# A selective-scan layer with a routed FFN on one core: B, C and the state laid over 128 partitions, upper half zero

## The chip, the cores and the metric

One core of a Trainium2 chip runs the whole kernel in one launch. The metric is the device time of the launch in microseconds. The kernel before took 214.27 us (median of 3 runs: 214.48, 214.27 and 211.29). The profiled execution, from which all rows below come, took 211.06 us, of which 209.0 us lie between its first and its last instruction.

## The reference, cut to what matters

The input is 2048 tokens of 128 channels. A LayerNorm and a Mamba-2 block come first, then a LayerNorm and a top-1 routed FFN (8 experts, 160 places each) with an overflow FFN for the tokens that find no place. Both add to a residual stream. In the Mamba-2 block each token has a B and a C vector of N = 64 numbers and x of 4 heads by 64. In the reference the scan is

```
Y_diag = einsum('bcln,bcsn,bhcls,bcshp->bclhp', Cq, Bq, Lmat, X)
states = einsum('bcln,bhcl,bclhp->bchpn', Bq, decay_states, X)
state(c+1) = exp(A_cum of chunk c) * state(c) + states(c)
Y_off  = einsum('bcln,bchpn,bhcl->bclhp', Cq, state, exp(A_cum))
```

The kernel cuts the 2048 tokens into 16 chunks of 128 and carries a state of 64 by 256 numbers (N by head and channel) from chunk to chunk.

## The kernel before, in words

The program is written by hand: each engine has its own list of instructions, in the order of the text, and semaphores join them. No planner is involved. Names below are those of the functions and tiles; lines are those of the profile.

Up to about 60 us all tokens go through LayerNorm, the input projection, the convolution and the sums of decay. GpSimd (POOL) makes constants first (L387 to L426), then waits for the first projected channels to multiply the first taps (`first_taps`, L436). SyncE issues the transfers. For each chunk it loads B and C transposed into `bcT` (L321) and B by token into `btok` (L322).

Then comes the scan, 16 chunks c in 8 pairs i. Pairs 0 to 2 and 7 are written out, pairs 3 to 6 are a loop. For a chunk TensorE (PE) runs `front(c)`: the scores B·C (L936, stationary `bcT`, 64 partitions by 128 columns, 128 columns moving), the state increment (L937, stationary `btok`, 128 by 64, 256 columns moving) and the readout C·state (L941, stationary `bcT`, 64 by 128, 256 columns moving). Each float32 product is two weight loads and two matmuls in the trace. `front(c)` waits for the chunk's loads, for `xw` (POOL L486) and for the state of the chunk before (VectorE, `carry_state`, L1320). Later PE turns the gated output (`turn_yg`, L959), multiplies scores with inputs (`diag`, L949) and projects (`project`, L968). ScalarE (ACT) scales the readout (L688), makes the decay (L680), squares (`junk`, L700) and takes the transposes out (`ygT`, L705). VectorE (DVE) masks scores (`cb`, L1308), mixes (`m_t`, L1329), sums, gates (`yg`) and adds the residual. POOL makes `xw`, `xdt`, `dxs` (L486, L493, L494), the two norm factors (`msq` L498, `rms` L503, and L508 to L516) and issues the indirect stores of routed tokens (`scatter`, L534). One pair behind, the same engines run the second LayerNorm, the router and the overflow FFN (L975 to L1026). In pairs 0 and 1 the gate projections z of groups 1 to 3 (`z_proj`, L873, on PE; `gate`, L616, on ACT) are interleaved.

After the scan the slots are loaded back, the experts run (PE L1112 and L1126) and POOL adds their rows to the output (L586).

Of the kernel before, what the change touches and what calls it, by code (L numbers as in the profile page):

```python
# [24 lines left out]
P = 128  # L25
T = 2048
D = 128
NT = T // P
DI = 256
H = 4  # L30
HD = DI // H
N = 64
# [38 lines left out]
ALU = mybir.AluOpType  # L71
# [4 lines left out]
def build(nc, x, sheet, in_w, out_w, router_w, ow1, ow2, w1, w2, out):  # L76
    with ExitStack() as ctx:
        def sb(name, shape, dt=F32):
            return ctx.enter_context(nc.sbuf_tensor(name, shape, dt))

        def sem(name):
            return ctx.enter_context(nc.semaphore(name))


        bc_dram = nc.dram_tensor("bc_dram", [P, T], F32, kind="Internal").ap()
# [35 lines left out]
        xs_all = sb("xs_all", [P, NT, DI + N])  # L121
        dt_all = sb("dt_all", [P, NT * H])
        a_all = sb("a_all", [P, NT * H])
        ex_all = sb("ex_all", [P, 3, NT * H])
# [14 lines left out]
        late = sb("late", [P, 2 * H * P + FB * 2 * P])  # L139
        acc = (sb("acc", [P, NB, GW]), late[:, 0:NB * GW].rearrange("p (m t) -> p m t", m=NB))  # L140
        cv = sb("cv", [P, NB, GW])
        sp = sb("sp", [P, 20, NT * H])
        nA = sb("nA", [P, 2, H])
        sums = sb("sums", [P, 3, NT * H])
        ncs_all = sb("ncs_all", [P, NT * H])
        csT = sb("csT", [NT * H, P])


        bcT = sb("bcT", [N, 2, 2, P])
        btok = sb("btok", [P, 2, N])  # L150
        csb = sb("csb", [P, 2, H * P])
        xdt = sb("xdt", [P, 2, DI])
        xw = sb("xw", [P, 2, DI])
# [1 line left out]
        decay = late[:, 0:2 * H * P].rearrange("p (k n) -> p k n", k=2)  # L155
        cb = sb("cb", [P, 2, P])
        m_t = sb("m_t", [P, 2, H * P])
        state = sb("state", [N, DI])
        y_off = sb("y_off", [P, 2, DI])
        y_sum = sb("y_sum", [P, DI])  # L160
        y_skip = sb("y_skip", [P, 2, DI])
# [48 lines left out]
        bank = [ctx.enter_context(nc.psum_tensor(f"bank{i}", [P, 512], F32)) for i in range(8)]  # L210
# [3 lines left out]
        x_in = [sem(f"x_in{g}") for g in range(G)]  # L214
        w_in = sem("w_in")
        const0, consts, filled = sem("const0"), sem("consts"), sem("filled")
        zeroed, consts_v = sem("zeroed"), sem("consts_v")

        rx_ready, tap0_step, tap01_ready, ncs_ready = sem("rx_ready"), sem("tap0_step"), sem("tap01_ready"), sem("ncs_ready")
        st1_ready, mv1_ready, v1_ready, r1_ready, s1_ready, xn_ready, xs1_ready, xx_ready, tap0_ready = (  # L220
# [12 lines left out]
        bc_in = [sem("bc_in0"), sem("bc_in1")]  # L233
# [3 lines left out]
        cbst_done, off_done, decay_ready, cb_ready, state_ready, m_ready = (  # L237
            sem("cbst_done"), sem("off_done"), sem("decay_ready"), sem("cb_ready"),
            sem("state_ready"), sem("m_ready"))
# [44 lines left out]
        @block.sync  # L284
        def _(sp_q):
            x_t = x.rearrange("(t p) d -> p t d", p=P)
            out_t = out.rearrange("(t p) d -> p t d", p=P)
            rows_t = slots_dram.rearrange("(t p) r -> p t r", p=P)
            sp_q.dma_start(x_all[:, 0:GT, :], x_t[:, 0:GT, :]).then_inc(x_in[0], 16)
            sp_q.dma_start(par[:, :], sheet).then_inc(par_in, 16)  # L290
            sp_q.dma_start(win[:, :], in_w).then_inc(win_in, 16)
            for g in range(1, G):
                sp_q.dma_start(x_all[:, g * GT:(g + 1) * GT, :], x_t[:, g * GT:(g + 1) * GT, :]).then_inc(x_in[g], 16)
            sp_q.dma_start(wout[:, :, :], out_w).then_inc(wout_in, 16)
            sp_q.dma_start(wrt[:, :], router_w).then_inc(ffn_in, 16)
            sp_q.dma_start(wo1[:, :], ow1).then_inc(ffn_in, 16)
            sp_q.dma_start(wo2[:, :, :], ow2).then_inc(ffn_in, 16)

            sp_q.wait_ge(zeroed, 2)
            sp_q.dma_start(rows_t, fill[:, :, :]).then_inc(filled, 16)  # L300

            def store_bc(g):

                sp_q.wait_ge(cv_ready, g * NB + NB)
                sp_q.dma_start(bc_dram[:, g * GW:(g + 1) * GW], cv[:, 2, :]).then_inc(bc_stored, 16)

            def load_sums(c, k):
                sp_q.dma_start(csb[:, k, :], cs_dram[bass.ds(c * H, H), :].rearrange("h l -> (h l)").partition_broadcast(P))\
                    .then_inc(csb_in[k], 16)

            store_bc(0)
            store_bc(1)

            sp_q.wait_ge(csT_ready, 1)
            sp_q.dma_start(cs_dram, csT[:, :]).then_inc(cs_stored, 16)
            sp_q.wait_ge(cs_stored, 16)
            for k in range(2):
                load_sums(k, k)
            def load_chunk(c, k):

                sp_q.dma_start(bcT[:, k, :, :], bc_dram[:, bass.ts(c, P)].rearrange("(b n) t -> n b t", b=2)).then_inc(bc_in[k], 16)  # L321
                sp_q.dma_start(btok[:, k, :], xs_all[:, bass.ds(c, 1), DI:DI + N].rearrange("p a n -> p (a n)")).then_inc(bc_in[k], 16)  # L322


            store_bc(2)
            sp_q.wait_ge(bc_stored, 32)
            sp_q.wait_ge(xs_ready, GT)
            for k in range(2):
                load_chunk(k, k)
            store_bc(3)  # L330

            def ahead(c, k, chunk=True, sums=True):

                if chunk:

                    sp_q.wait_ge(off_done, c + 1)
                    load_chunk(c + 2, k)
                if sums:

                    sp_q.wait_ge(decay_ready, c + 2)  # L340
                    load_sums(c + 3, 1 - k)

            def store_pair(q, rows_of=outrow):
                sp_q.wait_ge(outrow_ready, q + 1)
                sp_q.dma_start(out_t[:, bass.ds(2 * q, 2), :], rows_of[:, :, :]).then_inc(stored, 16)

            sp_q.wait_ge(decay_ready, 1)
            load_sums(2, 0)

            def pair(i):  # L350
                late = isinstance(i, int) and i >= PAIRS - 2
                last = isinstance(i, int) and i >= PAIRS - 1
                for k in range(2):
                    ahead(2 * i + k, k, chunk=not last, sums=not (last or late and k == 1))
                    if k == 0 and begun(i - 2):
                        store_pair(i - 3)

                sp_q.dma_start(w1s[:, bass.ds(i, 1), :], w1[:, bass.ds(i, 1), :]).then_inc(w_in, 16)
                sp_q.dma_start(w2s[:, bass.ds(i, 1), :, :], w2[:, bass.ds(i, 1), :, :]).then_inc(w_in, 16)

            pair(0)

            sp_q.wait_ge(bc_stored, 16 * G)
            sp_q.wait_ge(xs_ready, NT)
            for i in range(1, 3):
                pair(i)
            with sp_q.Fori(3, PAIRS - 2) as i:
                pair(i)
            for i in range(PAIRS - 2, PAIRS):
                pair(i)  # L370
            store_pair(PAIRS - 3)


            sp_q.wait_ge(scattered, 32 * PAIRS)
            sp_q.wait_ge(filled, 16)
            for n in range(3):
                part = slice(4 * n, min(4 * n + 4, ST))
                sp_q.dma_start(rows[:, part, :], rows_t[:, part, :]).then_inc(rows_in[n], 16)
            store_pair(PAIRS - 2)
            store_pair(PAIRS - 1, outrow_last)  # L380
            sp_q.wait_ge(stored, 16 * PAIRS)
            sp_q.wait_ge(added, 16 * ST)
# [3 lines left out]
        def _(pool):  # L386
# [24 lines left out]
                               pattern=[[1, P]], channel_multiplier=-1).then_inc(consts, 1)  # L411
            ln1_factor(1, 3)
            pool.memset(state[:, :], 0.0).then_inc(consts, 1)
            pool.memset(eps[:, :], EPS).then_inc(consts, 1)
            pool.memset(none[:, :], 0).then_inc(consts, 1)
            pool.memset(eps_sum[:, :], EPS * DI).then_inc(consts, 1)
# [420 lines left out]
        def _(pe):  # L837
# [83 lines left out]
            pe.wait_ge(wout_in, 16)  # L921
            pe.wait_ge(consts_v, 3)
            pe.wait_ge(ffn_in, 48)


            y_bank = (bank[0], bank[2])

            def front(c, k, i):

                b_t, c_t = bcT[:, k, 0, :], bcT[:, k, 1, :]  # L930
                pe.wait_ge(bc_in[k], 32 * i + 32)
                pe.wait_ge(xw_ready, c + 1)
                if begun(c):

                    pe.wait_ge(state_ready, c)
                pe.matmul(bank[1][:, 0:P], b_t, c_t, start=True, stop=True)  # L936
                pe.matmul(bank[1][0:N, P:P + DI], btok[:, k, :], xw[:, k, :], start=True, stop=True).then_inc(cbst_done, 1)  # L937
                if begun(c - 1):

                    pe.wait_ge(y_step, 2 * c - 3)  # L940
                pe.matmul(y_bank[k][:, 0:DI], c_t, state[:, :], start=True, stop=True).then_inc(off_done, 1)  # L941
# [219 lines left out]
        def _(dve):  # L1161
# [148 lines left out]
            def carry_state(c, q=None):  # L1310
                if q is not None:

                    dve.wait_ge(st2_ready, 2 * q + 2)
                    if begun(q):
                        dve.wait_ge(nm2_ready, q)

                dve.wait_ge(off_done, c + 1)
                for h in range(H):
                    of_head = state[:, h * HD:(h + 1) * HD]
                    last = dve.scalar_tensor_tensor(out=of_head, in0=of_head, scalar=ex_all[0:N, 2, bass.ds(c * H + h, 1)],  # L1320
                                                    in1=bank[1][0:N, P + h * HD:P + (h + 1) * HD], op0=ALU.mult, op1=ALU.add)
                last.then_inc(state_ready, 1)

            def mix(c, k):
# [210 lines left out]
```

## Time and profile before

| | |
|---|---|
| runs, us | 214.48, 214.27, 211.29 (median 214.27) |
| profiled execution, us | 211.06 |
| its span, us | 209.0 |
| mean granted TensorE clock, of full speed | 0.901 |
| busy: PE, PEld, DVE, ACT, POOL, us | 162.4, 121.3, 142.2, 120.8, 137.1 |

PE is the matmuls, PEld the loads of stationary operands, which can lie beside matmuls. A busy PE is not PE at its peak, since ends of matmuls are modelled and records of neighbours overlap. Idle time in square brackets is that of the engine just before the instruction, followed by what ended it; "issue" is time in which the profile shows nothing to wait for. The granted clock is 1.00 at 2.4 GHz and 0.50 at 1.2 GHz.

### The profile page before, as it was taken

What the parts mean: (1) busy time and instruction counts of PE and PEld (TensorE: products, weight loads), DVE (VectorE), ACT (ScalarE), POOL (GpSimd) and SP (SyncE); (2) the same over time, 40 slices, a digit from 0 to 9 for tenths busy, and PEclk for the clock granted to TensorE, in tenths of its full rate; (3) what the DMA queues carried; (4) which work ended last, traced back from release to release, by engine and by line L of the source; (5) the groups of instructions that cost most, each with busy time, mean ns of one, the idle gap of its engine ahead of it and who ended that gap; (6) DMA issues with size and microseconds to landing.
All of it is one profiled execution on the core that took longest, in us unless ns stands there. A gap on an engine that the chain in (4) does not pass through costs nothing.

```text
span 209.0 us, 3749 instructions
## 1 busy us (share of the span) xinstructions
PE 162.4 (78%) x907; PEld 121.3 (58%) x907; DVE 142.2 (68%) x454; ACT 120.8 (58%) x334; POOL 137.1 (66%) x215
## 2 busy tenths in 40 slices
PE   0179972197538999599999999999999769699930
PEld 0146631053223666466877778777878558699820
DVE  2695799999954458288897888898987631544400
ACT  2047595428655469878878778778776342334310
POOL 2371689885968525375779798888976743036883
PEclk9999997559755579999999999999999988999996
DMA  5800050100611241612433525256040100503342
GB/s 140 271 2 0 28 149 0 50 3 9 188 50 50 84 155 45 178 40 69 158 119 108 166 70 174 76 184 180 18 121 22 36 8 21 160 3 30 35 38 25
DMA packets 19615, 17.04 MB, mean 82 GB/s; under 512 B 4062, under 2 KB 14444, under 8 KB 19601
## 3 DMA queue, kind: packets, MB, share of 16 engines
q1 hardware_dynamic: 17648, 15.56, 24.9%
q0 software_dynamic: 1952, 1.32, 4.7%
q8 instruction: 5, 0.08, 0.2%
q14 instruction: 10, 0.07, 0.1%
HBM read 12.24 MB, written 4.50 MB: 80 GB/s over the span
## 4 chain that ended last, share of the span: by engine, by line
POOL 27%; DVE 21%; PE 21%; issue 19%; DMA 5%; POOLq 2%; ACT 1%; SPq 1%; DVEq 0%; ACTq 0%
DVE late L1206 6%; POOL slots_dram L534 4%; DVE acc L1206 4%; PE bank L1112 4%; POOL xdt L493 3%; POOL xw L486 3%; POOL dxs L494 3%; POOL rs L514 3%; POOL rms L503 3%; PE bank L1126 3%; DMA x_all<-in_x 2%; POOL msq L498 2%; PE bank L864 2%; POOL out_rows L586 2%; PE bank L855 2%
## 5 line engine op out<-in xcount | busy, mean ns | idle before, releaser
L586 POOL DMA_INDIRECT out_rows<-raw,tok x10 | 15.6, 1556 | 9.6 <-ACT raw L821 6.8
L680 ACT ACTIVATE late<-csb,ncs_all 128x128 f32<-128x128 f32 x64 | 20.3, 400 | 0.0
L737 ACT ACTIVATE late<-bank,par 128x256 f32<-128x256 f32 x28 | 12.7, 473 | 12.0 <-PE bank L995 12.0
L534 POOL DMA_INDIRECT slots_dram<-rowS,sloti x14 | 14.6, 1041 | 5.9 <-issue 5.9
L688 ACT ACTIVATE y_off<-bank,ex_all 128x64 f32<-128x64 f32 x64 | 14.7, 317 | 5.7 <-PE bank L941 5.6
L885 PE MATMUL bank<-ident,cv 128*128 128x128 f32 x32 | 8.7, 361 | 12.0 <-ACT cv L628 7.5
L949 PE MATMUL bank<-xdt,m_t 128*128 128x64 f32 x128 | 17.3, 281 | 0.6 <-issue 0.6
L949 PEld LDWEIGHTS bank<-xdt,m_t 128*128 128x128 f32 x128 | 16.3, 200 | 1.7 <-issue 1.5
L498 POOL TENSOR_TENSOR msq<-ssq,eps_sum 128x1 f32<-128x1 f32 x16 | 5.0, 310 | 17.8 <-ACT junk L700 17.8
L995 PE MATMUL bank<-xfT,wo 128*128 128x256 f32 x56 | 15.4, 397 | 0.1
L1320 DVE SCALAR_TENSOR_TENSOR state<-state,ex_all,bank 64x64 f32<-64x64 f32 x64 | 13.5, 267 | 2.8 <-PE bank L941 2.8
L864 PE MATMUL bank<-xnT,win 128*128 128x512 f32 x24 | 15.4, 776 | 0.0
L1026 PE MATMUL bank<-wo,late 128*128 128x128 f32 x112 | 15.2, 290 | 0.0
L1026 PEld LDWEIGHTS bank<-wo,late 128*128 128x128 f32 x112 | 13.9, 200 | 0.1
L400 POOL TENSOR_TENSOR r<-v,mhalf 128x4 f32<-128x4 f32 x8 | 8.7, 1084 | 7.5 <-DVE v L1177 7.5
L603 ACT ACTIVATE raw<-bank 128x512 f32<-128x512 f32 x12 | 7.1, 591 | 11.0 <-PE bank L864 11.0
L1329 DVE SCALAR_TENSOR_TENSOR m_t<-late,cb 128x512 f32<-128x512 f32 x16 | 13.2, 828 | 0.0
L436 POOL TENSOR_TENSOR tap<-raw,par 128x512 f32<-128x512 f32 x4 | 5.7, 1434 | 10.6 <-DVE acc L1206 5.1
L885 PEld LDWEIGHTS bank<-ident,cv 128*128 128x128 f32 x32 | 3.9, 169 | 14.7 <-ACT cv L628 7.2
L848 PE MATMUL bank<-ident,xn 128*128 128x128 f32 x16 | 3.9, 390 | 10.9 <-DVE xn L1186 10.9
L486 POOL TENSOR_TENSOR xw<-xs_all,w_all 128x256 f32<-128x256 f32 (+1 forms) x16 | 10.7, 674 | 2.3 <-DVE w_all L1298 2.3
L494 POOL TENSOR_TENSOR dxs<-xs_all,dskip 128x256 f32<-128x256 f32 x16 | 12.2, 763 | 0.0
(176 smaller groups left out, 480.3 us busy)
## 6 DMA issues: line engine op xcount, KB each, us to landing
csb<-cs_dram SPq DMA_DIRECT2D x16, 256.0 KB, 3.5
w1s<-in_w SPq DMA_DIRECT2D x8, 256.0 KB, 3.6
w2s<-in_w SPq DMA_DIRECT2D x8, 256.0 KB, 4.0
x_all<-in_x SPq DMA_DIRECT2D x4, 256.0 KB, 5.0
bc_dram<-cv SPq DMA_DIRECT2D x4, 256.0 KB, 2.4
bcT<-bc_dram SPq DMA_DIRECT2D x16, 64.0 KB, 2.6
out_rows<-outrow SPq DMA_DIRECT2D x7, 128.0 KB
slots_dram<-fill SPq DMA_DIRECT2D x1, 645.0 KB, 5.5
```

What stands on the lines that cost most here:

```text
L486: pool.tensor_tensor(by_head(xw[:, k, :], HD), by_head(xs_of(c), HD), heads(w_all[:, bass.ds(c * H, H)], HD), ALU.mult).then_inc(xw_ready, 1)
L494: pool.tensor_tensor(dxs[:, k, :], xs_of(c), dskip[:, :], ALU.mult).then_inc(dxs_ready, 1)
L534: pool.indirect_dma_start(slots_dram, bass.IndirectOffsetOnAxis(ap=sloti[:, j:j + 1], axis=0), rowS[:, j, :], None, bounds_check=SLOTS - 1 ...
L586: pool.indirect_dma_start(out, bass.IndirectOffsetOnAxis(ap=tok[:, t:t + 1], axis=0), yrow[:, t, :], None, bounds_check=T - 1, oob_is_err= ...
L680: last = act.activation(decay[:, k, h * P:(h + 1) * P], csb[:, k, h * P:(h + 1) * P], ACT.Exp, bias=ncs_all[:, bass.ds(c * H + h, 1)])
L688: last = act.activation(y_off[:, k, h * HD:(h + 1) * HD], bank[2 * k][:, h * HD:(h + 1) * HD], ACT.Copy, scale=ex_all[:, 0, bass.ds(c * H ...
L864: pe.matmul(bank[1 + m][:, :], win[:, DI + m * P:DI + (m + 1) * P], xnT[:, g * GW:(g + 1) * GW], start=True, stop=True).then_inc(xbc_done, 1)
L949: last = pe.matmul(y_bank[k][:, DI + h * HD:DI + (h + 1) * HD], m_t[:, k, h * P:(h + 1) * P], xdt[:, k, h * HD:(h + 1) * HD], start=True, ...
L995: pe.matmul(bank[6 + b % 2][:, 0:2 * P], wo1[:, b * P:(b + 1) * P], xfT[:, :], start=True, stop=True).then_inc(hid_done, 1)
L1026: last = pe.matmul(to[:, j * D:(j + 1) * D], h[:, b, j * P:(j + 1) * P], wo2[:, b, :], start=(b == 0), stop=(b == FB - 1))
L1206: dve.scalar_tensor_tensor(out=to, in0=raw[:, m, g * GW + k:(g + 1) * GW + k], scalar=col(C_CONVW + m * TAPS + k), in1=before, op0=ALU.mul ...
L1320: last = dve.scalar_tensor_tensor(out=of_head, in0=of_head, scalar=ex_all[0:N, 2, bass.ds(c * H + h, 1)], in1=bank[1][0:N, P + h * HD:P + ...
```

## The change

The tiles `bcT`, `btok` and `state` are made over 128 partitions (or columns, for `btok`); their upper halves are zeroed once and never written by the loads, so that all three products of `front` are 128x128 stationary. `bcT` and `btok` are zeroed by two memsets on POOL, after `ln1_factor(1, 3)`; SyncE waits for them ahead of the first `load_chunk`, PE ahead of the first `front`, through a new semaphore `halves`. The state update runs on 128 partitions. A scratch tile `sp` loses four unused rows.

```
-        sp = sb("sp", [P, 20, NT * H])
+        sp = sb("sp", [P, 16, NT * H])
-        bcT = sb("bcT", [N, 2, 2, P])
-        btok = sb("btok", [P, 2, N])
+        bcT = sb("bcT", [P, 2, 2, P])
+        btok = sb("btok", [P, 2, P])
-        state = sb("state", [N, DI])
+        state = sb("state", [P, DI])
...
-                sp_q.dma_start(bcT[:, k, :, :], bc_dram[:, bass.ts(c, P)].rearrange("(b n) t -> n b t", b=2)).then_inc(bc_in[k], 16)
-                sp_q.dma_start(btok[:, k, :], xs_all[:, bass.ds(c, 1), DI:DI + N].rearrange("p a n -> p (a n)")).then_inc(bc_in[k], 16)
+                sp_q.dma_start(bcT[0:N, k, :, :], bc_dram[:, bass.ts(c, P)].rearrange("(b n) t -> n b t", b=2)).then_inc(bc_in[k], 16)
+                sp_q.dma_start(btok[:, k, 0:N], xs_all[:, bass.ds(c, 1), DI:DI + N].rearrange("p a n -> p (a n)")).then_inc(bc_in[k], 16)
             sp_q.wait_ge(bc_stored, 32)
+            sp_q.wait_ge(halves, 2)
...
             pool.memset(state[:, :], 0.0).then_inc(consts, 1)
+            pool.memset(bcT[:, :, :, :], 0.0).then_inc(halves, 1)
+            pool.memset(btok[:, :, :], 0.0).then_inc(halves, 1)
...
             pe.wait_ge(ffn_in, 48)
+            pe.wait_ge(halves, 2)
...
-                pe.matmul(bank[1][0:N, P:P + DI], btok[:, k, :], xw[:, k, :], start=True, stop=True).then_inc(cbst_done, 1)
+                pe.matmul(bank[1][:, P:P + DI], btok[:, k, :], xw[:, k, :], start=True, stop=True).then_inc(cbst_done, 1)
...
-                    last = dve.scalar_tensor_tensor(out=of_head, in0=of_head, scalar=ex_all[0:N, 2, bass.ds(c * H + h, 1)],
-                                                    in1=bank[1][0:N, P + h * HD:P + (h + 1) * HD], op0=ALU.mult, op1=ALU.add)
+                    last = dve.scalar_tensor_tensor(out=of_head, in0=of_head, scalar=ex_all[:, 2, bass.ds(c * H + h, 1)],
+                                                    in1=bank[1][:, P + h * HD:P + (h + 1) * HD], op0=ALU.mult, op1=ALU.add)
```

## Rows read from the trace of the kernel before

**Rows 1.** The page, part 4: shares of the chain that ended last.

```profile
POOL 27%; DVE 21%; PE 21%; issue 19%; DMA 5%; POOLq 2%; ACT 1%; SPq 1%; DVEq 0%; ACTq 0%
```

**Rows 2.** Stretches: us, PE, PEld, DVE, ACT, POOL busy (count), PEclk, DMA share, GB/s.

```profile
119.00:130.70 11.70, 11.70 (x80) 9.23 (x79) 10.25 (x42) 8.86 (x30) 10.08 (x19) 1.00 0.43 131
...
74.00:75.00 1.00, 1.00 (x4) 0.73 (x4) 0.81 (x2) 0.67 (x2) 0.00 (x0) 0.50 0.40 141
75.00:76.00 1.00, 1.00 (x5) 0.64 (x4) 0.00 (x0) 0.43 (x2) 0.00 (x0) 0.88 0.61 127
```

**Rows 3.** Waits of POOL and PEld, 107.4 to 142.4: total us, times, longest.

```profile
POOL slots_dram L534 <- issue: 3.1, 7, 0.6
POOL rms L503 <- POOL msq L498: 1.0, 6, 0.2
POOL rowS L528 <- issue: 0.6, 3, 0.2
...
PEld bank L936 <- POOL xw L486: 1.1, 3, 0.4
```

**Rows 4.** Timeline of PEld: start us, us, engine, line, tiles [idle before].

```profile
125.53 1.86 PEld L1026 LDWEIGHTS bank<-wo,late 128*128 128x128 f32 x16
127.51 0.29 PEld L936 LDWEIGHTS bank<-bcT 64*128 64x128 f32 x2
127.93 0.19 PEld L937 LDWEIGHTS bank<-xw,btok 128*64 128x64 f32 x2
128.50 0.29 PEld L941 LDWEIGHTS bank<-state,bcT 64*128 64x128 f32 x2 [0.39 <-issue]
129.13 0.20 PEld L959 LDWEIGHTS bank<-ident,yg 128*128 128x128 f32 x2 [0.33 <-issue]
129.30 0.97 PEld L949 LDWEIGHTS bank<-xdt,m_t 128*128 128x128 f32 x8
```

**Rows 5.** Timeline, one z projection in pair 1, clock 1.00.

```profile
82.42 1.60 PEld L873 LDWEIGHTS bank<-win,xnT 128*128 128x128 f32 x8
82.48 1.95 PE L873 MATMUL bank<-win,xnT 128*128 128x256 f32 x8
```

**Rows 6.** Timeline, `front(1)` and what follows it, clock 0.50.

```profile
68.07 0.50 PEld L936 LDWEIGHTS bank<-bcT 64*128 64x128 f32 x2 [1.72 <-issue]
...
69.83 0.50 PEld L941 LDWEIGHTS bank<-state,bcT 64*128 64x128 f32 x2 [0.76 <-issue]
...
70.98 1.78 PEld L949 LDWEIGHTS bank<-xdt,m_t 128*128 128x128 f32 x8 [0.65 <-issue]
...
72.74 3.19 PE L873 MATMUL bank<-win,xnT 128*128 128x256 f32 x8
```

**Rows 7.** Timeline, waits for PE and ACT in pairs 0 to 2.

```profile
77.95 0.38 ACT L705 ACTIVATE ygT<-bank 128x256 f32<-128x256 f32 x1 [0.99 <-PE bank L959]
...
89.66 0.19 POOL L498 TENSOR_TENSOR msq<-ssq,eps_sum 128x1 f32<-128x1 f32 x1 [4.16 <-ACT junk L700]
...
91.02 0.38 ACT L705 ACTIVATE ygT<-bank 128x256 f32<-128x256 f32 x1 [1.44 <-PE bank L959]
...
100.59 0.19 POOL L498 TENSOR_TENSOR msq<-ssq,eps_sum 128x1 f32<-128x1 f32 x1 [1.92 <-ACT junk L700]
```

**Rows 8.** The page, part 5: the state update.

```profile
L1320 DVE SCALAR_TENSOR_TENSOR state<-state,ex_all,bank 64x64 f32<-64x64 f32 x64 | 13.5, 267 | 2.8 <-PE bank L941 2.8
```

**Rows 9.** Timeline of POOL before the first taps.

```profile
14.36 0.30 POOL L413 MEMSET state<- 64x256 f32 x1
...
19.91 1.10 POOL L436 TENSOR_TENSOR tap<-raw,par 128x512 f32<-128x512 f32 x1 [4.59 <-ACT raw L603]
...
23.30 1.17 POOL L460 MEMSET fill<- 128x1290 f32 x1
```

**Rows 10.** Timeline, one looped pair: the same POOL instruction beside and without `m_t`.

```profile
120.66 1.09 DVE L1329 SCALAR_TENSOR_TENSOR m_t<-late,cb 128x512 f32<-128x512 f32 x1
...
121.17 0.62 POOL L498 TENSOR_TENSOR msq<-ssq,eps_sum 128x1 f32<-128x1 f32 x1
...
123.76 0.18 POOL L498 TENSOR_TENSOR msq<-ssq,eps_sum 128x1 f32<-128x1 f32 x1
```

More of the change, by code:

```diff
@@ L216, in build @@
         const0, consts, filled = sem("const0"), sem("consts"), sem("filled")
-        zeroed, consts_v = sem("zeroed"), sem("consts_v")
+        zeroed, consts_v, halves = sem("zeroed"), sem("consts_v"), sem("halves")
         rx_ready, tap0_step, tap01_ready, ncs_ready = sem("rx_ready"), sem("tap0_step"), sem("tap01_ready"), sem("ncs_ready")
```

## The prediction, made before the changed kernel was run

> **What bounds the kernel now.** I read the chain of waits first: POOL has the largest share, PE and DVE have a fifth each, so no one engine bounds the whole and the stage of the change, 64 to 152 us, must be read in pieces [rows 1]. By stretch, a looped pair (pairs 3 to 6) shows PE with no idle at all, but PE's records overlap; POOL is busy 10.08 of 11.70 us [rows 2]. The waits settle which of the two paces the loop. In three looped pairs POOL waits for no other engine: its 4.7 us of idle are its own issue (3.1 and 0.6) and its own `msq` (1.0). PE's weight loads do wait for POOL, 1.1 us in three pairs, always for `xw` [rows 3]. So in pairs 3 to 6 POOL paces and PE follows with some 0.4 us a pair to spare. Earlier it is the other way: POOL sits 4.16 us before one `msq` and 1.92 us before another, each ended by ACT's `junk`, and ACT's `ygT` waits 0.99 and 1.44 us for PE's transpose, which stands behind a `front` in PE's list [rows 7]. The last such POOL wait ends at 100.59. The window for a gain on PE is therefore from 64 to about 100 us: `front(0)` to `front(6)`.
>
> **What a change of stationary shape costs.** In the loop the load of L941 (64x128) starts only after 0.39 us of idle behind L937 (128x64), and L959 (128x128) after 0.33 us behind L941; between L959 and L949, both 128x128, there is none, although both carry semaphore waits [rows 4]. At half clock the gap before L941 is 0.76 us, twice as long [rows 6]. So the gap follows the engine's own work, not a semaphore: a load of another shape doesn't start while the matmuls before it run. One warm front, from L936's first load to L959's, takes 129.13 - 127.51 = 1.62 us [rows 4].
>
> Without shape changes I price it by neighbours that are all 128x128: 16 loads of L1026 in 1.86 us, 0.116 us for a pass of 128 columns [rows 4]; 8 passes of 256 columns in 1.60 us by the loads and 1.95 us by the matmuls, 0.20 to 0.244 each [rows 5]. Two passes of 128 and four of 256 are 2 x 0.116 + 4 x 0.20 to 0.244 = 1.03 to 1.21 us. The saving is 0.41 to 0.59 us for a warm front; I take 0.5, the middle. At the way in, L936's load starts 0.12 us after the last load of L1026 (125.53 + 1.86 = 127.39) [rows 4]; that is left out, since many fronts start from a wait anyway.
>
> Here a rule speaks against the change. L1026 has 16 loads and 16 matmuls of one and the same shape, and a new pass starts every 0.116 us, so that loads lie beside matmuls of the same rows [rows 4]; in L873 8 loads and 8 matmuls together take 1.95 us, the matmuls alone 8 x 0.20 [rows 5]. The Trainium skill (TensorE: Matmul & The Clock Gate, Packing small matmuls — row/col tiling) says that a weight load overlaps a running matmul only when the two use different row groups. By that rule three 128-row products would still load one after the other and the fronts would save nothing; I take the rows, and keep the rule as a rival.
>
> **The terms.** `front(0)`, at clock 0.50: only its two inner shape changes lie before the readout that ACT and DVE wait for. The inner changes are two of three, so two thirds of a cold front's saving. `front(1)`: 70.98 - 68.07 = 2.91 us from its first load to that of L949 [rows 6]; twice the warm estimate is 2.06 to 2.42, so it saves 0.49 to 0.85, I take 0.6. `front(0)` then saves 0.33 to 0.57, I take 0.4. Behind them stand `diag(0)` and the z projection, which began at 72.74 and ran 3.19 us [rows 6]; the granted clock went from 0.50 to 0.88 in the microsecond from 75 to 76, that is to full speed at about 75.24 [rows 2]. Arriving 1.0 us earlier, all eight passes run at the lower level: 8 x 0.40 to 0.488 = 3.2 to 3.9 us, which gives back 0 to 0.7, I take 0.3. `front(2)` (ahead of the transpose that `ygT` at 77.95 waits for) saves 0.5. `front(3)` is not counted: after 77.95 ACT works without a wait for PE until its z gates. `front(4)` (ahead of the transpose that ends the 1.44 us wait at 91.02 [rows 7]) saves 0.5. `front(5)` and `front(6)` end in front of transposes whose inputs or readers are later than they, so 0. Sum: 0.4 + 0.6 - 0.3 + 0.5 + 0.5 = 1.7 us; between ends 0.9 (0.33 + 0.49 - 0.7 + 2 x 0.41) and 2.6 (0.33's upper end 0.57 + 0.85 + 2 x 0.59).
>
> From 100.59 on POOL paces. PE saves about 1.0 us a pair there too, and waits that much longer for `xw`: 0 on the end. What is late next in the early pairs is ACT, which has the z gates between its decays there.
>
> **The smaller edits.** Two memsets on POOL: the nearest are 256 columns in 0.30 us and 1290 in 1.17 us; 512 and 256 columns are some 0.8 us together, between 0.6 and 1.5. Behind them POOL only has short constants and then 4.59 us of idle until the first channels come [rows 9]: nothing. Were that cover gone, all of it would be added ahead of the taps. The waits for `halves` on SyncE and PE come behind the convolution, whose first taps start at 19.91, the memsets at about 15 [rows 9]: nothing, though the chunk loads and the last `bc_dram` store stand behind SyncE's wait. The loads move the same bytes. The state update has 64 columns on 128 partitions in place of 64: 267 ns of one stays [rows 8]; all other DVE work runs on 128 partitions, and the ends are 0 and, were time to double with partitions, 4 x 0.27 us a chunk, which no row suggests. Nor does a smaller `sp` issue anything. The `btok` load grows from 0.19 to the 0.29 us that two loads of 128 columns take in L936 [rows 4], beside matmuls: 0; exposed it would be 0.1 us a chunk.
>
> **The forecast.** 211.06 - 1.7 = 209.4 us on the scale of the profiled execution. The runs lie 0.2, 3.2 and 3.4 us above that execution, with a median 3.2 above; no row shows why, and it isn't known on which side the runs of the changed kernel will fall. I place the number 1.1 us above the sum, at 210.5 us.
>
> **Rivals.** All on the profiled scale.
> - *The clock rises sooner.* Fronts without gaps leave PE less idle before 75 us. If full speed is there when the z projection starts, its passes take 1.95 us [rows 5] in place of 3.19 [rows 6]: 1.24 more, and the 0.3 is not given back: 1.7 + 0.3 + 1.24 = 3.2, 207.8 us. For it: the rise came in work without gaps. Against: PE is busy throughout from 74 to 75 us and still at 0.50 [rows 2], and had passes to run from 68 us on [rows 6].
> - *The loop gives too.* POOL's `msq` takes 0.62 us beside DVE's `m_t` and 0.18 us without it [rows 10]: the two hinder each other. If faster fronts move DVE's work off POOL's, two such encounters a pair, 0.44 us each, vanish in four pairs: 3.5 us more, 205.9. Against: DVE is tied to POOL by `rms` in each pair.
> - *Slower: more such encounters.* The same price the other way, in the same place: if DVE's two-input work slides onto two more POOL instructions in each of pairs 3 to 6, POOL loses 3.5 us, less the 1.7 gained: 212.9 us. It decides from 0.43 us a pair (1.7 / 4). For it: POOL has no idle to take it in [rows 3]. Against: as above.
> - *Loads don't overlap.* By this the fronts keep their 1.62 us and `btok` adds 0.1 us in the four counted fronts: 211.5 us. The 0.116 us of L1026 speaks against it. This is the rule of the Trainium skill named above (TensorE: Matmul & The Clock Gate, Packing small matmuls — row/col tiling); the trace does not agree.
>
> **Chances.** Forecast 0.52, clock 0.15, loop 0.10, slower 0.10, no overlap 0.13. The range goes from 206.8 (between the two better rivals) to 213.4 (the rivals near 212 and 213, and the sum with the 3.4 us of the upper runs, 212.8); the forecast's own is 208.5 to 212.8. About 2% is what a measurement of this kernel can tell from no change, since its runs differ by 1.5%. Faster by over 2% are the loop rival and, as the median before lies among the upper runs, a share of the forecast and the clock: 0.24. Slower by over 2% is the upper end of the slower rival: 0.06. The rest, 0.70, is within 2%.
>
> **What would show it.** Right: no idle of PEld before L941 and L959; 1.0 to 1.2 us from L936 to L959; the last POOL wait for `junk` ending near 98.9 in place of 100.59; looped pairs still near 11.7 us; PEld waiting some 1.4 us a pair for `xw`. Wrong: a front still at 1.6 us; a looped pair under 11 or over 12 us; the clock at 1.00 before 73 us.

## The result, and the profile after

The changed kernel took 209.41 us (median of 20 runs, 206.24 to 214.16), the kernel before 213.01 us on the same chips (median of 20 runs, 209.69 to 216.23). The ratio is 0.9877, with a 95% interval from 0.9846 to 0.9907: faster by 1.2%, which is within 2%. Ratios here are taken over the runs within 1.5% of each kernel's own fastest, medians over all runs. The profiled execution took 207.67 us with a span of 205.4 (before 211.06 and 209.0), at a mean granted clock of 0.895 (before 0.901).

**The front.** The timeline of the weight loads (PEld) in a looped pair of the changed kernel: start us, us, engine, line, tiles. L940, L941, L945, L963 and L953 are the lines that were L936, L937, L941, L959 and L949 in [rows 4].

```profile
123.72 0.30 PEld L940 LDWEIGHTS bank<-bcT 128*128 128x128 f32 x2
123.95 0.30 PEld L941 LDWEIGHTS bank<-xw,btok 128*128 128x128 f32 x2
124.28 0.41 PEld L945 LDWEIGHTS bank<-state,bcT 128*128 128x128 f32 x2
124.71 0.36 PEld L963 LDWEIGHTS bank<-ident,yg 128*128 128x128 f32 x2
```

The two idle gaps of 0.39 and 0.33 us in [rows 4] are gone. From the first load of the scores to that of the transpose it is 124.71 - 123.72 = 0.99 us in place of 1.62. Each load starts about as the one ahead of it ends (0.23, 0.33 and 0.43 us after that one's start), so the loads lie beside matmuls of the same 128 rows: in this trace PE's matmuls of the increment run from 124.06 to 124.66 us, and the readout's loads start at 124.28.

**The loop.** POOL's `xw`, one period apart, and the waits of POOL and of PEld in three looped pairs of the changed kernel (total us, times, longest), to be held against [rows 3].

```profile
116.89 0.72 POOL L489 TENSOR_TENSOR xw<-xs_all,w_all 128x256 f32 x1
...
128.52 0.72 POOL L489 TENSOR_TENSOR xw<-xs_all,w_all 128x256 f32 x1
```

```profile
POOL slots_dram L537 <- issue: 3.2, 7, 0.7
POOL rms L506 <- POOL msq L501: 1.0, 6, 0.2
...
```

```profile
PEld bank L940 <- POOL xw L489: 2.8, 3, 1.1
PEld bank L953 <- issue: 1.2, 2, 0.6
```

The period is 11.63 us, as before (11.64 and 11.63). POOL's waits are what they were. What PE saved in the loop it now waits: 2.8 us for `xw` (before 1.1), and 1.2 us ahead of `diag`.

**The early pairs.** POOL's waits for `junk` in pairs 0 to 2. First two of the kernel before that are not in [rows 7], then all five of the changed kernel (chunks 0 to 4).

```profile
77.03 0.19 POOL L498 TENSOR_TENSOR msq<-ssq,eps_sum 128x1 f32<-128x1 f32 x1 [6.48 <-ACT junk L700]
...
82.70 0.19 POOL L498 TENSOR_TENSOR msq<-ssq,eps_sum 128x1 f32<-128x1 f32 x1 [2.27 <-ACT junk L700]
```

```profile
74.06 0.19 POOL L501 TENSOR_TENSOR msq<-ssq,eps_sum 128x1 f32<-128x1 f32 x1 [3.54 <-ACT junk L703]
...
78.42 0.19 POOL L501 TENSOR_TENSOR msq<-ssq,eps_sum 128x1 f32<-128x1 f32 x1 [0.53 <-ACT junk L703]
85.87 0.19 POOL L501 TENSOR_TENSOR msq<-ssq,eps_sum 128x1 f32<-128x1 f32 x1 [4.65 <-ACT junk L703]
...
93.03 0.27 POOL L501 TENSOR_TENSOR msq<-ssq,eps_sum 128x1 f32<-128x1 f32 x1 [2.02 <-ACT junk L703]
97.29 0.19 POOL L501 TENSOR_TENSOR msq<-ssq,eps_sum 128x1 f32<-128x1 f32 x1 [2.05 <-ACT junk L703]
```

With the waits of [rows 7] at 89.66 and 100.59 (and 96.32 for chunk 3), the lead of the changed kernel is 2.97 us at chunk 0, 4.28 at chunk 1, 3.79 at chunk 2, 3.29 and 3.30 at chunks 3 and 4. At the last such wait of the scan (157.79, before 161.40) and at the end of the span it is 3.6. So the gain of this execution is made before chunk 2, some of it is lost again by chunk 3, and 0.3 us comes back by the end of the scan, 0.2 of it in the first looped pair (from its `xw` at 105.78 to the next at 109.36 it is 3.58 us, before 3.77).

**The clock** goes with this. Stretches of the changed kernel (us, busy PE, PEld, DVE, ACT, POOL, PEclk, DMA share, GB/s), and the z projection that follows `front(1)`:

```profile
66.00:67.00 1.00, 0.72 (x2) 0.01 (x1) 0.54 (x3) 0.25 (x2) 0.91 (x1) 0.71 0.01 2
67.00:68.00 1.00, 0.25 (x2) 0.28 (x3) 1.00 (x5) 0.68 (x4) 0.92 (x2) 1.00 0.00 0
...
84.00:85.00 1.00, 1.00 (x5) 0.82 (x5) 0.00 (x0) 0.24 (x2) 0.00 (x0) 0.50 0.43 164
```

```profile
69.80 1.95 PE L876 MATMUL bank<-win,xnT 128*128 128x256 f32 x8
```

The granted clock rose to full speed near 66.6 us, where before it rose at 75.24 [rows 2]. `front(1)` and the z projection ran at 2.4 GHz: 1.95 us in place of the 3.19 of [rows 6]. Then it fell: 0.50 from 83.6 to 87.1 us, after PE had stood 2.13 us for ACT's z gate ahead of 82.28. The kernel before has the same 2.13 us ahead of 86.56 and stayed at full speed. Was the gain, then, the clock's or the fronts'? That is what the experiments had to part.

### The profile page after: what moved, and what is told of

Read it like the earlier page. It is cut to its first block, busy times and chain, and to the rows that moved or that the text cites. A ratio compares the mean times of both kernels' runs of the same rounds, so it can differ in the third digit from the quotient of the medians.

```text
span 205.4 us, 3752 instructions
## 1 busy us (share of the span) xinstructions
PE 155.5 (76%) x907; PEld 125.0 (61%) x907; DVE 141.2 (69%) x454; ACT 119.6 (58%) x334; POOL 137.5 (67%) x217
## 3 DMA queue, kind: packets, MB, share of 16 engines
q0 software_dynamic: 1952, 1.32, 4.7%
## 4 chain that ended last, share of the span: by engine, by line
POOL 25%; PE 20%; DVE 20%; issue 17%; ACT 8%; DMA 5%; POOLq 2%; SPq 1%; DVEq 0%; ACTq 0%
DVE late L1210 6%; POOL slots_dram L537 4%; PE bank L867 4%; PE bank L1116 4%; DVE acc L1210 3%; POOL xw L489 3%; POOL rs L517 3%; PE bank L1130 3%; POOL xdt L496 3%; DMA x_all<-in_x 2%; POOL rms L506 2%; POOL dxs L497 2%; POOL out_rows L589 2%; POOL msq L501 2%; ACT late L683 2%
## 5 line engine op out<-in xcount | busy, mean ns | idle before, releaser
L953 PE MATMUL bank<-xdt,m_t 128*128 128x64 f32 x128 | 16.5, 272 | 1.7 <-issue 1.7
L953 PEld LDWEIGHTS bank<-xdt,m_t 128*128 128x128 f32 x128 | 15.5, 192 | 2.9 <-issue 2.6
L1324 DVE SCALAR_TENSOR_TENSOR state<-state,ex_all,bank 128x64 f32<-128x64 f32 x64 | 13.6, 275 | 1.4 <-PE bank L945 1.0
L1030 PEld LDWEIGHTS bank<-wo,late 128*128 128x128 f32 x112 | 14.4, 205 | 0.2
L1354 DVE SCALAR_TENSOR_TENSOR x_all<-bank,rms,x_all 128x128 f32<-128x128 f32 (+1 forms) x16 | 5.5, 346 | 10.6 <-PE bank L972 5.4
```

What stands on the lines that cost most here:

```text
L953: last = pe.matmul(y_bank[k][:, DI + h * HD:DI + (h + 1) * HD], m_t[:, k, h * P:(h + 1) * P], xdt[:, k, h * HD:(h + 1) * HD], start=True, ...
L1030: last = pe.matmul(to[:, j * D:(j + 1) * D], h[:, b, j * P:(j + 1) * P], wo2[:, b, :], start=(b == 0), stop=(b == FB - 1))
```

## The experiments

Two theories. **Direct**: a change of stationary shape costs PE a gap; without changes the fronts of the early pairs end sooner, about 1.7 us in all, and the loop gives nothing. **Clock**: PE's denser work brings full speed sooner, or holds it, and most of the gain is that. Against both stood the rival that the loop gives something too.

**What is paid for: rows, columns or changes?** `k_only` lays the contraction of the scores and the readout over 128 rows and leaves the increment at 64 columns; `m_only` does only the reverse.

```
k_only, against the changed kernel (the state update likewise on 64 partitions):
-                pe.matmul(bank[1][:, P:P + DI], btok[:, k, :], xw[:, k, :], ...
+                pe.matmul(bank[1][0:N, P:P + DI], btok[:, k, 0:N], xw[:, k, :], ...
m_only, against the changed kernel:
-                b_t, c_t = bcT[:, k, 0, :], bcT[:, k, 1, :]
+                b_t, c_t = bcT[0:N, k, 0, :], bcT[0:N, k, 1, :]
-                pe.matmul(y_bank[k][:, 0:DI], c_t, state[:, :], ...
+                pe.matmul(y_bank[k][:, 0:DI], c_t, state[0:N, :], ...
```

Expected of `k_only`:

> Only bcT and state lie over 128 partitions; btok stays 128x64, so two shape changes stand in each front (into and out of the increment) where before there were four. If the price is paid per change: a front of 1.25 to 1.4 us from its first load to that of the transpose behind it, with idle ahead of the readout and none ahead of the transpose; ratio 0.990 to 0.998. If only the 64 partitions cost: 1.0 to 1.1 us; if only the 64 columns: 1.5 to 1.6 us.

Expected of `m_only`:

> Only btok is padded to 128 columns; scores and readout stay 64x128, so the four shape changes of before all stand. If the price is paid per change: a front of 1.6 us as before, idle ahead of readout and transpose, ratio 0.997 to 1.003. If the 64 columns were the cost: 1.1 to 1.3 us and a ratio of 0.99.

A warm front of `k_only`, then one of `m_only`, in the timeline of PEld:

```profile
88.02 0.30 PEld L940 LDWEIGHTS bank<-bcT 128*128 128x128 f32 x2
88.44 0.19 PEld L941 LDWEIGHTS bank<-xw,btok 128*64 128x64 f32 x2
89.02 0.30 PEld L945 LDWEIGHTS bank<-state,bcT 128*128 128x128 f32 x2 [0.39 <-issue]
89.34 0.36 PEld L963 LDWEIGHTS bank<-ident,yg 128*128 128x128 f32 x2
```

```profile
88.14 0.29 PEld L940 LDWEIGHTS bank<-bcT 64*128 64x128 f32 x2
88.56 0.30 PEld L941 LDWEIGHTS bank<-xw,btok 128*128 128x128 f32 x2
89.19 0.29 PEld L945 LDWEIGHTS bank<-state,bcT 64*128 64x128 f32 x2 [0.33 <-issue]
89.81 0.20 PEld L963 LDWEIGHTS bank<-ident,yg 128*128 128x128 f32 x2 [0.33 <-issue]
```

`k_only` has two changes of shape (into the increment and out of it) and takes 89.34 - 88.02 = 1.32 us. `m_only` has four, as the kernel before, and takes 89.81 - 88.14 = 1.67 us, although its increment is full. The stretch measured starts at the first load of the scores, so the change on the way in lies ahead of it: of the four it holds three. None gives 0.99 us, two give 1.32, three give 1.62 to 1.67: 0.16 to 0.23 us a change. The idle gaps stand where the shape changes, and none stands between equal shapes. The Trainium skill (TensorEngine Tiling (Array Packing), Key Properties) says that a change of tiling mode, not of tile alone, drains the engine; the gaps of 0.33 and 0.39 us agree.

In time, `m_only` came to 212.59 us (ratio 0.9978, 0.9922 to 1.0035): nothing, as its fronts say. `k_only` came to 214.55, beside 213.32 of the kernel before on the same chip, although its fronts are shorter. Its four runs spread from 210.12 to 217.6, too far to tell a gain or a loss of 1%, so the time expected of it isn't shown. The run of 210.12 us had a mean granted clock of 0.892, the three longer ones 0.879, 0.867 and 0.869: the clock is in it again, though without traces of them the place isn't known. The trace of the run of 210.12, in which the clock rose at 74.3 us and not early, does show the gain: POOL's wait for `junk` of chunk 4 ended at 99.58 in place of 100.59, 0.85 us sooner when the start of the scan (63.09, before 63.25) is taken off. In `m_only`, read the same way, it ended 0.13 us later.

**Which chunks pay?** `early_new` uses the new shapes in `front(0)` to `front(6)`, `late_new` from `front(7)` on (there `full` is `early == False`); the rest keeps 64 rows and columns.

```
             def front(c, k, i):
-                b_t, c_t = bcT[:, k, 0, :], bcT[:, k, 1, :]
+                early = isinstance(c, int) and c <= 6
+                full = early == True
+                rows = slice(0, P if full else N)
+                b_t, c_t = bcT[rows, k, 0, :], bcT[rows, k, 1, :]
...
```

The increment, the readout and the state update use `rows` likewise.

Expected of `early_new`:

> 128x128 products in front(0) to front(6) alone, the old shapes from front(7) on (the zeroed tiles and the waits as in the changed kernel). If the whole gain lies ahead of the point where POOL paces: as the changed kernel, ratio to before 0.985 to 0.991 (measured for the changed kernel: 0.988), the fronts 0.99 us long before and 1.6 us after, looped pairs 11.6 us. Rival, that faster fronts in the loop give a part: clearly less than the changed kernel, 0.992 to 0.997.

Expected of `late_new`:

> The mirror image: old shapes in front(0) to front(6), 128x128 from front(7) on. If POOL paces the loop: no gain, ratio 0.997 to 1.003, looped pairs 11.6 us, and PE's weight loads waiting about 0.9 us a pair for xw where before it was 0.35. Rival, that the loop gives too: 0.990 to 0.996 and looped pairs of 11.3 us or less.

`early_new` took 209.81 us (ratio 0.9898, 0.9824 to 0.9971), the gain of the whole change. `late_new` took 214.19 us, the kernel before 214.74 in the same session: no gain. The ratio, 1.0112 (1.0039 to 1.0185), says a small loss, which neither theory had foreseen, and the medians don't (six runs from 213.28 to 218.32, beside eleven from 210.5 to 216.89). A loss in time is therefore not shown. In its trace the loop's period is 11.63 us, and PE's loads wait 3.1 us for `xw` in three pairs (before 1.1). What it lost in that execution is at its tail. POOL's last wait for `junk` in the scan, of the kernel before and then of `late_new`, and stretches of `late_new`:

```profile
161.40 0.19 POOL L498 TENSOR_TENSOR msq<-ssq,eps_sum 128x1 f32<-128x1 f32 x1 [1.39 <-ACT junk L700]
```

```profile
162.40 0.19 POOL L501 TENSOR_TENSOR msq<-ssq,eps_sum 128x1 f32<-128x1 f32 x1 [3.12 <-ACT junk L703]
```

```profile
155.00:156.00 1.00, 0.44 (x2) 0.20 (x2) 0.54 (x2) 1.00 (x5) 0.96 (x2) 1.00 0.98 284
156.00:157.00 1.00, 0.64 (x3) 0.67 (x4) 0.93 (x6) 0.17 (x1) 1.00 (x3) 0.67 0.27 100
...
163.00:164.00 1.00, 1.00 (x10) 1.00 (x10) 0.00 (x0) 0.00 (x0) 0.56 (x3) 0.92 0.00 0
```

PE did its work in the loop sooner and waited more. In pair 7 the clock fell at 156.3 and came back at 163.2, and the last wait grew by 3.12 - 1.39 = 1.7 us. In the kernel before, the clock is 1.00 throughout that stretch (152 to 164). Whether the edit brought the fall is not shown: it is one trace, and the changed kernel's own trace has no such fall at this place.

`early_new` gives the cold front too. Its profiled execution was the longest of its runs (213.19 us; the clock was at 0.50 again from 94.9 to 101.8 us), so it is read only up to there: the clock was 0.50 up to 74 us, and PEld shows

```profile
67.94 0.50 PEld L943 LDWEIGHTS bank<-bcT 128*128 128x128 f32 x2 [1.73 <-issue]
68.32 0.55 PEld L944 LDWEIGHTS bank<-xw,btok 128*128 128x128 f32 x2
68.95 0.76 PEld L948 LDWEIGHTS bank<-state,bcT 128*128 128x128 f32 x2
69.81 2.04 PEld L956 LDWEIGHTS bank<-xdt,m_t 128*128 128x128 f32 x8
```

69.81 - 67.94 = 1.87 us, where [rows 6] have 2.91. The clock rose at 74.4 here, with the same early fronts as the changed kernel, whose trace has 66.6. Both happen; what decides between them stays open. So this execution is the case that the forecast assumed. Its waits for `junk` ended at 76.18, 81.70, 88.66 and 95.00 us (chunks 0 to 3), which, with a scan that started 0.16 us later, is 1.0, 1.2, 1.2 and 1.5 us of lead over the kernel before without an early rise.

**Is it the clock?** `warm_before` and `warm_after` put five 128x512 products, whose results are never read, ahead of the last transposes before the scan. In both the scan starts later: its first `xw` at 64.63 and 64.68 us, in place of 63.25.

```
+            pe.wait_ge(raw_ready, G * NB)
+            for n in range(5):
+                pe.matmul(bank[3][:, :], ident[:, :], xnT[:, 0:GW], start=True, stop=True)
             turn_cv(3)
```

Expected of `warm_before`:

> The kernel before with five extra 128x512 products (their result is never read) in the time in which PE waits for the last convolved group, so that the clock is up when front(0) starts. If the clock is a part of the gain, the early rise (66 us in the changed kernel's profile, 75 us in that of before) can be had without the change: clock 1.00 by 61 us, ratio 0.978 to 0.990. If the clock gives nothing: 0.997 to 1.003.

Expected of `warm_after`:

> The changed kernel with the same five products. With the clock up in both, what is left between warm_before and this is the shape changes alone: 2/3 of 0.6 us for front(0), and 0.6 us each for front(1), front(2) and front(4), some 2.2 us, ratio 0.968 to 0.980 to before. If the gain of the change was mostly the clock: less than 1 us between the two.

`warm_before` took 212.95 us (ratio 0.9858, 0.9737 to 0.998), `warm_after` 207.91 us (0.9806, 0.9709 to 0.9903). The first ratio rests on two runs of six, 208.69 and 208.74 us; the others took 212.32 to 215.66. The medians are 5.0 us apart, where 2.2 or under 1 was expected, so this pair doesn't size the direct part. In both traces the clock was full from 60.5 us on, so both start the scan warm. The stretches after `front(0)`, of `warm_before` and then of `warm_after`:

```profile
67.00:68.00 1.00, 0.04 (x1) 0.00 (x0) 0.92 (x5) 0.92 (x4) 0.87 (x4) 0.65 0.00 0
68.00:69.00 1.00, 0.93 (x3) 0.73 (x4) 0.53 (x1) 0.01 (x1) 1.00 (x1) 0.50 0.19 57
```

```profile
67.00:68.00 1.00, 0.20 (x2) 0.23 (x3) 1.00 (x5) 0.73 (x4) 0.87 (x4) 1.00 0.00 0
68.00:69.00 1.00, 1.00 (x7) 0.90 (x7) 0.52 (x2) 0.00 (x0) 1.00 (x1) 1.00 0.38 98
```

In the execution with the old shapes the clock was lost again at 67.3 and came back at 77.5; in the one with the new shapes it held to 91.2. PE is nearly idle from 67 to 68 us in both. That the shapes decide this is not shown: the two runs of `warm_before` at 208.7 us had a mean granted clock of 0.925, its traced one 0.893, so the old shapes don't always lose it.

**The direct part alone.** `kept_before` and `kept_after` hold the clock in both kernels: fewer fill-in products ahead of the scan, then one or a few of 128x256 at places of pairs 0 to 2 where PE stood (one behind `front(0)`, ahead of `front(3)`, behind `front(5)` and behind `diag(4)`, four ahead of the z projection of group 3), and three ahead of the last transpose. None of their results is read.

```
+            pe.wait_ge(raw_ready, G * NB)
+            for n in (GW, GW, GW // 2):
+                pe.matmul(bank[3][:, 0:n], ident[:, :], xnT[:, 0:n], start=True, stop=True)
             turn_cv(3)
...
+            def fill_in(n):
+                for _ in range(n):
+                    pe.matmul(bank[7][:, 0:2 * P], ident[:, :], xnT[:, 0:2 * P], start=True, stop=True)
             front(0, 0, 0)
+            pe.wait_ge(xs_ready, NT)
+            fill_in(1)
...
+            for n in range(3):
+                pe.matmul(bank[0][:, 0:2 * P], ident[:, :], xnT[:, 0:2 * P], start=True, stop=True)
             turn_xf(PAIRS - 1, row_last, 3)
```

Expected of `kept_before`:

> The kernel before with extra products whose results are never read, set where PE is idle (ahead of the last convolved group, after front(0), ahead of front(3), between the z projections of pair 1, twice in pair 2, and ahead of the last tile's transpose), so that the granted clock holds at 1.00 from 61 us to the end of the scan. If a low clock between 60 and 100 us and near 170 us is what costs the kernel before its slower runs: ratio 0.975 to 0.990 and a spread of the runs under 1%. Rival, that the fill-ins only stand in PE's way: 1.000 to 1.010.

Expected of `kept_after`:

> The changed kernel with the same extra products. With the clock held in both kernels the difference between kept_before and this is the work saved in the counted fronts (0, 1, 2, 4), by the 1.62 and 0.99 us of a front 2 to 2.5 us, so ratio to before 0.963 to 0.980, and the fastest version so far. If the gain of the change came from the clock alone: within 0.7 us of kept_before.

They took 206.83 us (ratio 0.9732, 0.9664 to 0.9799) and 205.83 us (0.9728, 0.9668 to 0.9789): both under the changed kernel, but only 1.0 us apart, between what the two theories expected, and the profiled spans 2.0 apart. The spread of the runs expected of `kept_before`, under 1%, was missed (205.85 to 208.96). To size the difference the same two were timed again.

Expected of `kept_before_2`:

> The kernel before with the fill-in products of kept_before, timed again over more rounds beside kept_after_2, to size what the 128x128 shapes are worth when the clock is held. If the direct gain is that of the profiles (1.8 us at the last wait of POOL for junk), its median lies 1.5 to 2.5 us above kept_after_2's; if most of the change's gain was the clock, 0.5 to 1.2 us.

Expected of `kept_after_2`:

> The changed kernel with the same fill-in products, timed again. Direct theory: median 1.5 to 2.5 us under kept_before_2's. Clock theory: 0.5 to 1.2 us under it. It is the base for loop_pe and loop_pool as well.

207.79 us (0.9799, 0.9722 to 0.9876) and 205.42 us (0.9698, 0.963 to 0.9765), 2.4 us apart. Over both sets, 12 runs each, the medians are 207.49 and 205.59: 1.9 us (the means 1.6). In all four traces the clock is at 1.00 from 62 to 163 us, past the end of the scan. The traces of the second set agree with the 1.9, and show where it comes from. POOL's waits for `junk` in `kept_before_2`, then in `kept_after_2`:

```profile
72.91 0.19 POOL L498 TENSOR_TENSOR msq<-ssq,eps_sum 128x1 f32<-128x1 f32 x1 [2.17 <-ACT junk L700]
...
77.85 0.19 POOL L498 TENSOR_TENSOR msq<-ssq,eps_sum 128x1 f32<-128x1 f32 x1 [0.91 <-ACT junk L700]
84.82 0.19 POOL L498 TENSOR_TENSOR msq<-ssq,eps_sum 128x1 f32<-128x1 f32 x1 [4.16 <-ACT junk L700]
...
91.49 0.27 POOL L498 TENSOR_TENSOR msq<-ssq,eps_sum 128x1 f32<-128x1 f32 x1 [1.57 <-ACT junk L700]
95.91 0.19 POOL L498 TENSOR_TENSOR msq<-ssq,eps_sum 128x1 f32<-128x1 f32 x1 [1.94 <-ACT junk L700]
```

```profile
72.12 0.19 POOL L501 TENSOR_TENSOR msq<-ssq,eps_sum 128x1 f32<-128x1 f32 x1 [1.39 <-ACT junk L703]
...
76.47 0.19 POOL L501 TENSOR_TENSOR msq<-ssq,eps_sum 128x1 f32<-128x1 f32 x1 [0.26 <-ACT junk L703]
83.43 0.19 POOL L501 TENSOR_TENSOR msq<-ssq,eps_sum 128x1 f32<-128x1 f32 x1 [4.18 <-ACT junk L703]
...
89.78 0.41 POOL L501 TENSOR_TENSOR msq<-ssq,eps_sum 128x1 f32<-128x1 f32 x1 [1.09 <-ACT junk L703]
94.05 0.19 POOL L501 TENSOR_TENSOR msq<-ssq,eps_sum 128x1 f32<-128x1 f32 x1 [1.90 <-ACT junk L703]
```

Read down the pairs of rows. The lead is 0.79 us at chunk 0, 1.38 at chunk 1, 1.39 at chunk 2, 1.71 at chunk 3 and 1.86 at chunk 4, of which 0.1 was there when the scan began. Set against the 2.97, 4.28, 3.79, 3.29 and 3.30 of the kernels without fill-ins, this leaves 2.2, 2.9, 2.4, 1.6 and 1.4 us, an estimate of the clock's part in that execution. It came ahead of chunk 1 and went down again by the fall at 83 to 87 us.

**Does POOL pace the loop?** `loop_pe` adds one 128x256 product to each looped pair, ahead of the front that waits for `xw`; `loop_pool` adds two memsets on POOL ahead of `xw`. Both start from `kept_after`.

```
loop_pe, in pair(i) on PE:
+                if not isinstance(i, int):
+                    fill_in(1)
                 front(2 * i + 1, 1, i)
loop_pool, in pair(i) on POOL:
+                    if k == 0 and not isinstance(i, int):
+                        pool.memset(cv[:, 0, 0:DI], 0.0)
+                        pool.memset(cv[:, 1, 0:DI], 0.0)
                     if not last:
                         weighted(c + 2, k)
```

Expected of `loop_pe`:

> kept_after with one more 128x256 product, whose result is never read, in each looped pair ahead of the front that waits 0.87 us for xw. Price 0.40 to 0.49 us a pair. POOL paces: looped pairs stay at 11.63 us, PEld's wait for xw falls from 0.87 to about 0.4 us, time as kept_after_2 (within 0.3 us). PE paces as well: pairs of 12.0 to 12.1 us and 1.6 to 2.0 us more in all.

Expected of `loop_pool`:

> kept_after with two more memsets of 256 columns (0.30 us each) on POOL in each looped pair ahead of xw, into a tile that is no longer read. POOL paces: looped pairs grow from 11.63 to about 12.2 us, 2.4 us more in all. PE or DVE paces: pairs stay within 0.1 us of 11.63, POOL gives the time from waits.

`loop_pe` took 205.6 us (0.9698, 0.9612 to 0.9783), as `kept_after_2` in the same session (205.42). Its `xw` starts at 113.52, 125.16 and 136.81, 11.64 apart, and PE's wait for it fell from 0.87 us (in `kept_after`) to 0.62, where about 0.4 was expected: the added product cost nothing.

`loop_pool` took 210.39 us (0.9865, 0.9736 to 0.9994), 5.0 more than its base where 2.4 was expected, but most of that isn't the loop. Its trace is 4.6 us longer than that of `kept_after_2`. Of this 2.0 us were there when the scan began, ahead of any added memset (first `xw` at 64.73, there 62.69), and the last wait for `junk` was 1.3 us longer (2.67 and 1.39), with the clock at 0.50 from 154.0 to 157.4 us. The clock was at 0.50 from 106.2 to 109.6 us as well. The loop holds the other 1.3 us. In the timeline of POOL, late in the loop:

```profile
128.31 0.34 POOL L553 MEMSET cv<- 128x256 f32 x1
128.57 0.34 POOL L554 MEMSET cv<- 128x256 f32 x1
128.84 0.63 POOL L489 TENSOR_TENSOR xw<-xs_all,w_all 128x256 f32 x1
129.42 0.39 POOL L501 TENSOR_TENSOR msq<-ssq,eps_sum 128x1 f32<-128x1 f32 x1
...
140.64 0.64 POOL L489 TENSOR_TENSOR xw<-xs_all,w_all 128x256 f32 x1
```

`xw` came after 11.57, 12.17 and 140.64 - 128.84 = 11.80 us, in `kept_after_2` after 11.11, 11.63 and 11.65, where about 12.2 was expected of a steady pair; POOL's only waits in the loop are its own, as in [rows 3]. So POOL does pace, but 0.53 us of added work (128.31 to 128.84) grew the periods by 0.46, 0.54 and only 0.15, and the four pairs by 1.3 us for 2.1 added. In the last, most of the rest came back from the instructions behind the memsets: `xw` took 0.63 us in place of 0.73 and `msq` 0.39 in place of 0.62 (both in `kept_after_2`). It is the encounter of [rows 10], seen from the other side: DVE's `m_t` (from 128.06, 0.68 us) lay beside the memsets there, where a pair sooner it lay beside `xw` and `msq` (from 116.84, 1.10 us; these took 0.72 and 0.62).

## Why the prediction was right or wrong, point by point

- **The total.** 210.5 us was forecast, 209.41 measured, inside the range and within 2%. The sum on the scale of the profiled execution was 209.4, and that execution took 207.67: the gain there was 3.4 us, twice the 1.7 of the sum. The number came out near in part by luck, for two reasons that partly cancel: the clock term was wrong, and the runs fell further above the profiled execution (1.7 us) than the 1.1 that was allowed for.
- **The clock term (-0.3) failed.** It assumed that full speed comes at 75.24 us whatever PE does, so that a z projection that starts sooner runs longer at the lower level. In the profiled execution the clock was full at 66.6: the rival "the clock rises sooner" happened. It was priced at 207.8 us and given a chance of 0.15; the execution took 207.67. The argument against it, that PE was busy at 0.50 from 68 us on [rows 6], held the clock's rise to be a matter of later work. The whole price of the rival wasn't kept, since a fall at 83 to 87 us, which no case had, took some of it back. In `early_new` the rise came at 74.4, and there its z projection took 3.24 us, 0.05 more than before, so the term was too large in that case as well.
- **What a front saves** was right in kind and undersized. Taken: 0.5 us of a warm one (0.41 to 0.59) and 0.6 of the cold `front(1)` (0.49 to 0.85). Measured: 0.63 (1.62 to 0.99) and, in `early_new`, 1.04 (2.91 to 1.87). The stretch fell below the lower end of its estimate, 1.03 us, by its passes of 256 columns: two of them take 0.33 us in the increment and 0.43 in the readout, where 0.40 to 0.49 was taken from L873.
- **Where the path runs** was right. With the clock held, the sum has `front(0)` and `front(1)`, `front(2)` and `front(4)`, and zero for `front(3)`. The leads of the kept pair grow by 0.7 us up to chunk 0, by 0.6 to chunk 1, by nothing to chunk 2, by 0.5 to chunk 4. Together 1.75 us, beside the sum of 1.7, which holds -0.3 for the clock; without that term the sum says 2.0. In `early_new`, with the late rise that the forecast assumed, the leads were 1.0, 1.2, 1.2 and 1.5 us, where the sum's terms add up to 0.7, 1.2, 1.2 and 1.7.
- **The last wait for `junk`** was forecast near 98.9 and ended at 97.29, by the clock.
- **The loop gives nothing** was right for its steady pairs, with 0.3 us more of lead by the end of the scan: 11.63 us, and PE waits 1.3 us a pair (2.8 and 1.2 over three) where 1.4 was forecast, though a third of it stands ahead of `diag` and not at `xw`. `late_new` shows it alone (11.63 us, no gain), and `loop_pe` that PE has time to spare there. So the rival "the loop gives too" fell, and with it "more such encounters": POOL's waits are the same.
- **Loads don't overlap** fell: the loads of the new front start 0.23 to 0.43 us apart with no idle, and the front takes 0.99 us. The rule of the Trainium skill (TensorE: Matmul & The Clock Gate, Packing small matmuls — row/col tiling) would have left 1.62 us; the trace does not agree with it for loads of one full shape.
- **The smaller edits at nothing** were right as far as a trace shows it. The state update, on 128 partitions:

```profile
L1324 DVE SCALAR_TENSOR_TENSOR state<-state,ex_all,bank 128x64 f32<-128x64 f32 x64 | 13.6, 275 | 1.4 <-PE bank L945 1.0
```

It took 275 ns where [rows 8] have 267, and its idle time ahead fell from 2.8 to 1.4 us. The `btok` load grew from 0.19 to 0.30 us beside matmuls. The first `xw` of the scan started at 63.21 us, before at 63.25, so the memsets and the waits for `halves` cost nothing.

**The account.** Between the kernels the medians differ by 3.6 us, and by the ratio it is 1.2% (2.6 us). About 1.9 us of it is the fronts' own, by the kept pair (1.0 and 2.4 in its two sets), and 1.5 by the trace of `early_new`. In the profiled execution the rest goes with the clock. That it does so in the other runs is argued and not shown: the clock varies from run to run, and what sets it is not settled. The fastest version is the changed kernel with fill-in products, `kept_after`: 205.59 us over 12 runs, faster than both kernels.

## What to carry to other kernels

In a chain of short products on TensorE, count changes of stationary shape before columns and rows: filling small operands with zeros up to one common shape made a front of three products 1.6 times as quick, though it multiplies more. A shorter chain is worth that much only where PE ends the wait. The granted clock can differ between the two versions as well, in either direction (a rise 8.7 us sooner and a fall at 83.6 us, both in the changed kernel's one trace), so part the two by holding the clock in both versions with products that nobody reads. Such products are worth trying for themselves wherever PE has nothing to do ahead of a stage that it bounds.

## What the runs showed of the hardware that was not expected

- Fill-in products alone, in the kernel before, were worth more than the change: `kept_before` 0.9732 and 0.9799, against 0.9877.
- The same idle stretch of PE, 2.13 us ahead of the same projection, was followed by a fall of the clock in the changed kernel's trace and not in that of before.
- With less work on PE, `late_new` had the clock at 0.50 from 156.3 to 163.2 us in its trace and a last wait 1.7 us longer. That this made it slower over its runs is not shown (214.19 us against 214.74).
- Two memsets of 0.53 us on POOL, the engine that paces the loop, cost 0.46 and 0.54 us in two periods and 0.15 in the next, in which the instructions behind them no longer met DVE's `m_t`.
